# Expert FFNs on routed blocks of 256 rows, with the memory scan by itself between them

## The edit

The router's two choices of each token become places in a list per expert: `ranks` counts with matmuls on triangular and constant fp16 matrices, and GpSimd scatters the normalised rows (272 floats, with weights and token number) to those lists in DRAM with 8 indirect DMAs per tile. When all 8 tiles are routed, `tables` works out which expert each of the 39 blocks of 256 rows belongs to (9,984 rows for 8,192 choices; the count is fixed). A block is loaded, transposed, run through one expert whose index is a register, scaled, and added to the DRAM rows with two indirect DMAs, each block's adds waiting for those of the block before. The shared expert stays dense, tile by tile. The 8 steps of the scan run between the first FFN's blocks and the rest, with nothing else beside them; the last step has no constant matmuls any more (the start has 60 in place of 44). The apply steps are interleaved with the shared expert of the second FFN, and its 39 blocks come last. The loops are unrolled.

```diff
+ROWS = B * S
+BT = 256
+SUB = BT // 128
+NB = 2 * ROWS // BT + E - 1
+DUMP = BT
+XW = 272
+C_W, C_T = D, D + E
+NXG, NYB = 4, 4
+LIST = BT + ROWS
...
+            def load_blocks(ph):
+                for k in range(2):
+                    event, value = scattered(ph, NM - 2 + k)
+                    eng.wait_ge(event.sem, value)
+                eng.wait_ge(z_ld.sem, z_ld.at(0))
+                eng.wait_ge(tab_v.sem, tab_v.at(ph))
+                for b in range(NB):
+                    o = ph * NB + b
+                    row = eng.value_load(rowi[0:1, b:b + 1], min_val=0, max_val=E * LIST - BT)
+                    if b >= NXG:
+                        eng.wait_ge(bx_ps.sem, bx_ps.at(o - NXG))
+                        eng.wait_ge(bi.sem, bi.at(o - NXG))
+                    src = xg_rows[bass.ds(row, BT), :].rearrange("(s p) x -> p s x", s=SUB)
+                    eng.dma_start(xg[:, b % NXG, :, :], src).then_inc(xg_ld[b % NXG].sem, 16)
...
+            def scatter(ph, t):
+                pool.wait_ge(row_ok.sem, row_ok.at(ph * NM + t))
+                event = sc[t % 2]
+                for k in range(2):
+                    for j in range(NT):
+                        pool.indirect_dma_start(
+                            out=xg_rows[:, :],
+                            out_offset=bass.IndirectOffsetOnAxis(ap=sidx[:, t % 2, k, j:j + 1], axis=0),
+                            in_=xrow[:, t % 2, j, :], in_offset=None).then_inc(event.sem, 16)
+            def add_blocks(ph):
+                for h, s in ((ph, t) for t in range(NM)):
+                    event, value = stored(h, s)
+                    pool.wait_ge(event.sem, value)
+                for b in range(NB):
+                    o = ph * NB + b
+                    if o > 0:
+                        pool.wait_ge(y_add.sem, y_add.at(o - 1))
+                    for s in range(SUB):
+                        pool.wait_ge(by.sem, by.at(o, s + 1))
+                        pool.indirect_dma_start(
+                            out=targets[ph][:, :],
+                            out_offset=bass.IndirectOffsetOnAxis(ap=oidx[:, b, s:s + 1], axis=0),
+                            in_=yb[:, b % NYB, s, :], in_offset=None,
+                            compute_op=ALU.add).then_inc(y_add.sem, 16)
...
+            def blocks(ph):
+                def turn(b):
+                    o = ph * NB + b
+                    pe.wait_ge(xg_ld[b % NXG].sem, xg_ld[b % NXG].at(ph * ((NB - 1 - b % NXG) // NXG + 1) + b // NXG))
+                    if b >= 2:
+                        pe.wait_ge(bx_lo.sem, bx_lo.at(o - 2))
+                    for c in range(DC):
+                        for s in range(SUB):
+                            last = pe.transpose(ps_s[b % 2][:, c * BT + s * 128:c * BT + (s + 1) * 128],
+                                                xg[:, b % NXG, s, c * 128:(c + 1) * 128], ident)
+                    last.then_inc(bx_ps.sem, 1)
+                def hidden(b, e):
+                    o = ph * NB + b
+                    pe.wait_ge(bx_lo.sem, bx_lo.at(o))
+                    if b >= 2:
+                        pe.wait_ge(bg.sem, bg.at(o - 2))
+                    x_hi, x_lo = xgt[:, b % 2, 0, :, :], xgt[:, b % 2, 1, :, :]
+                    for c in range(IC):
+                        pairs = []
+                        for dc in range(DC):
+                            w = slice(dc * I + c * 128, dc * I + (c + 1) * 128)
+                            pairs += [(we_hi[:, e, w], x_hi[:, dc, :]), (we_hi[:, e, w], x_lo[:, dc, :]),
+                                      (we_lo[:, e, w], x_hi[:, dc, :])]
+                        products(ps_bh[b % 2][c // 2][:, (c % 2) * BT:(c % 2 + 1) * BT], pairs).then_inc(bm1.sem, 1)
+                def output(b, e):
+                    o = ph * NB + b
+                    pe.wait_ge(bhl.sem, bhl.at(o))
+                    if b >= 2:
+                        pe.wait_ge(by.sem, by.at(o - 2))
+                    h_hi, h_lo = hb[:, b % 2, 0, :, :], hb[:, b % 2, 1, :, :]
+                    for s in range(SUB):
+                        t = slice(s * 128, (s + 1) * 128)
+                        pairs = [(sh_h[0:64, :], b2hl[0:64, bass.ds(e * D, D)])]
+                        for c in range(IC):
+                            w = slice(DC * I + c * D, DC * I + (c + 1) * D)
+                            pairs += [(h_hi[:, c, t], we_hi[:, e, w]), (h_hi[:, c, t], we_lo[:, e, w]),
+                                      (h_lo[:, c, t], we_hi[:, e, w])]
+                        products(ps_y[b % 2][:, s * D:(s + 1) * D], pairs).then_inc(bm2.sem, 1)
+                def expert(b):
+                    return pe.value_load(expi[0:1, b:b + 1], min_val=0, max_val=E - 1)
+                guard((tab_v, tab_v.at(ph)), (acc_ok, acc_ok.at(ph * NM + NM - 1)))
+                now = expert(0)
+                turn(0)
+                turn(1)
+                hidden(0, now)
+                for b in range(NB):
+                    if b + 1 < NB:
+                        after = expert(b + 1)
+                        hidden(b + 1, after)
+                    if b + 2 < NB:
+                        turn(b + 2)
+                    output(b, now)
+                    now = after
...
-            wide = we_hi[:, 0, 0:512]
-            guard((id_h, id_h.at(0)))
-            keep_warm(ident_h[:, :], 44)
...
-            a = NM - 1
-            keep_warm(wide, 20)
-            ln_t(1, a)
-            project_kv(a)
...
+            for _ in range(60):
+                pe.matmul(ps_h[0][:, 0:128], ident_h[:, :], ident_h[:, :], start=True, stop=True)
...
+            for t in range(NM):
+                shared1(t)
+                ranks(t, ps_s[1])
+                if t + 1 < NM:
+                    ffn_t(t + 1, (lg_v, lg_v.at(t, 1)))
+                guard((b2_l, b2_l.at(0)))
+                shared2(t)
+                if t + 1 < NM:
+                    logits(t + 1)
...
+            blocks(0)
+            guard((y_add, y_add.at(NB - 1)))
+            for a in range(NM):
+                attn_t(a)
+                project(a, 0, 2 * D, lambda j: ps_s[j][:, :])
+                transposes(kn[:, :, :], ps_s[2:4], kt_ps, (k_ok, k_ok.at(a)), (p_s, p_s.at(a)))
+                w1_natural(a)
+                z(a, (mem_lo, mem_lo.at(a)))
+                h_t(a)
+                y(a)
+                gates(a)
+                dln_dyt(a)
+                dh(a)
+                dw1(a)
+                dw0(a)
+            attn_t(NM)
             project_q(NM)
-            dw0(a)
-            k_t(NM)
-            keep_warm(wide, 32, ps_y[1])
-            z_t(NM, (mem_lo, mem_lo.at(NM)))
-            keep_warm(wide, 14)
-            y(NM)
-            keep_warm(wide, 40)
-            ln_t(0, NM)
-            router(NM)
-            def apply_fill(M):
-                steps = apply_steps(M + 1)
-                return {2: [steps[0], lambda: weights_t(M)], 4: steps[1:2],
-                        5: [lambda: biases(M, (p_s, p_s.at(M + 1)))], 6: steps[2:3],
-                        8: [lambda: guard((b_ok, b_ok.at(M))), steps[3]], 10: steps[4:5],
-                        14: [lambda: ln_t(0, M + 1)], 15: [lambda: router(M + 1)]}
-            with pe.Fori(NM, 2 * NM - 1) as M:
-                experts(M, apply_fill(M))
-            M = 2 * NM - 1
-            experts(M, {2: [lambda: weights_t(M)], 5: [lambda: biases(M)]})
+            q_t(NM)
+            guard((mem_lo, mem_lo.at(NM)))
+            for t in range(NM):
+                a, o = NM + t, NM + t
+                z_t(a, (lg_v, lg_v.at(o - 1, 1)), (ln_lo[0], ln_lo[0].at(o - 1)))
+                if t > 0:
+                    shared1(o - 1)
+                    ranks(o - 1, ps_s[3])
+                y(a)
+                if t + 1 < NM:
+                    attn_t(a + 1, (h_ok, h_ok.at(a)), (ht_ok, ht_ok.at(a)), (x_att, x_att.at(t)))
+                    project_q(a + 1, (gelu_ok, gelu_ok.at(o - 1)))
+                if t > 0:
+                    shared2(o - 1)
+                ffn_t(o, (rk_ps, rk_ps.at(o - 1)), (slot_v, slot_v.at(o - 1)))
+                if t + 1 < NM:
+                    guard((ln_lo[0], ln_lo[0].at(o)))
+                    q_t(a + 1)
+                    guard((kt_ok, kt_ok.at(a + 1)))
+                logits(o)
+            o = 2 * NM - 1
+            shared1(o)
+            ranks(o, ps_s[3])
+            shared2(o)
+            blocks(1)
...
+            def blocks(ph):
+                def turned(b):
+                    o = ph * NB + b
+                    act.wait_ge(bx_ps.sem, bx_ps.at(o))
+                    if b >= 2:
+                        act.wait_ge(bm1.sem, bm1.at(o - 2))
+                    copy(xgt[:, b % 2, 0, :, :].rearrange("p c t -> p (c t)"), ps_s[b % 2][:, :], SX)\
+                        .then_inc(bx_hi.sem, 1)
+                def hidden(b):
+                    o = ph * NB + b
+                    for c in range(IC):
```

(218 more changed lines are left out.)

965 lines of the change are left out of this document (427 added, 538 removed).

## The program it belongs to

```python
def ffn(x):                      # x: (8*512, 256), called before and after the attention
    probs = softmax(x @ router_w + router_b)             # 8 experts
    topk_probs, topk_idx = top_k(probs, 2)
    weights = zeros.at[rows, topk_idx].add(topk_probs)   # 6 of 8 weights of a token are zero
    shared = gelu(x @ sw1 + sb1) @ sw2 + sb2             # hidden size 512
    h1 = gelu(einsum('td,edh->teh', x, rw1) + rb1)
    out = einsum('teh,ehd->ted', h1, rw2) + rb2
    return shared + einsum('ted,te->td', out, weights)

def step(carry, inp):            # attention: 8 chunks of 64 positions, one after the other
    mem, surp = carry
    grads = grad(loss_fn)(mem)   # loss of a two-layer memory (256 -> 512 -> 256) on the chunk
    clip = minimum(1 / (total_norm(grads) + 1e-6), 1)
    new_surp = eta * surp - grads * clip
    new_mem = beta * mem + new_surp

x = x + 0.5 * ffn(layernorm(x))
x = x + attn(layernorm(x))       # scan over the chunks, then the final memory applied to queries
x = x + 0.5 * ffn(layernorm(x))
```

## The kernel as it stood

| | |
|---|---|
| time, median of 3 | 2191.6 us |
| span of the profiled execution | 2190.5 us |
| PE busy | 2067.3 us (94%) |
| DVE busy | 1350.1 us (62%) |
| ACT busy | 1059.0 us (48%) |
| POOL busy | 152.6 us (7%) |
| chain that ended last | PE 77%, DVE 14%, issue 4%, ACT 4%, POOL 1% |
| low part, 128x512, DVE | 688 ns each |
| high part, 128x512, ACT | 620 ns each |
| gelu, 128x512, ACT | 688 ns each |
| `surprise` and `memory` updates, 128x2304, DVE | 2.62 us each |
| scaling of the gradients by the clip, 128x2304, DVE | 1.42 us |
| the two operations of the silu derivative, 128x2048, DVE | 2.28 and 2.29 us |
| low part of one expert's weights, 128x2048, DVE | 2.29 us |
| layer norm of a tile, DVE: statistics, aggregates, apply (4 each) | 0.41, 0.16, 0.41 us each |
| DMA traffic | 30.85 MB, no indirect DMA |

### Profiler output for the unedited kernel

The page is one execution under the profiler, slowest core; times in us unless marked ns, Lnnn a source line. Parts: engine busy times, 40 slices in busy tenths (PEclk is TensorE's granted clock), DMA queues, the critical chain, the costliest instruction groups (busy, mean ns, idle before and its releaser), DMA issues.

```text
span 2190.5 us, 37714 instructions
## 1 busy us (share of the span) xinstructions
PE 2067.3 (94%) x13898; PEld 1378.2 (63%) x13898; DVE 1350.1 (62%) x2956; ACT 1059.0 (48%) x1991; POOL 152.6 (7%) x217
## 2 busy tenths in 40 slices
PE   8999899999998999999986769999999999999999
PEld 5667566666565666666653436767676766666666
DVE  6767477486584783875745545556565555555554
ACT  6655355453553544545532235454545555555553
POOL 0001001001010010010010200000000000000000
PEclk9999999999999999999998889999999999999999
DMA  4200000000000000000000000000000000000000
GB/s 175 73 20 1 1 20 1 21 1 1 21 1 1 20 1 2 20 1 20 1 1 19 1 1 1 12 9 4 15 0 19 0 19 0 19 0 19 0 11 10
DMA packets 6746, 30.85 MB, mean 14 GB/s; under 512 B 736, under 2 KB 992, under 8 KB 5344
## 3 DMA queue, kind: packets, MB, share of 16 engines
q1 hardware_dynamic: 6480, 29.10, 3.8%
q10 hardware_dynamic: 144, 0.10, 0.0%
HBM read 20.81 MB, written 8.39 MB: 13 GB/s over the span
## 4 chain that ended last, share of the span: by engine, by line
PE 77%; DVE 14%; issue 4%; ACT 4%; POOL 1%; DVEq 0%; DMA 0%; ACTq 0%; POOLq 0%
PE ps_h L403 30%; PE ps_y L403 27%; PE ps_s L403 17%; DVE reg_e L1173 2%; PE ps_s L446 2%; DVE hl L943 1%; ACT gel L728 1%; DVE xt L975 1%; DVE d L1153 1%; DVE we_lo L943 1%; DVE d L1150 1%; DVE mem L1237 1%; DVE sur L1234 1%; ACT we_hi L703 1%; ACT reg_a L703 1%
## 5 line engine op out<-in xcount | busy, mean ns | idle before, releaser
L728 ACT ACTIVATE gel<-ps_h,cst 128x512 f32<-128x512 f32 x576 | 394.1, 688 | 535.8 <-PE ps_h L403 511.2
L403 PE MATMUL ps_y<-we_hi,hh 128*128 128x256 f16 x2304 | 628.2, 273 | 1.1 <-DVE xt L975 1.0
L403 PE MATMUL ps_y<-we_hi,hl 128*128 128x256 f16 x2304 | 628.0, 273 | 0.0
L403 PE MATMUL ps_y<-we_lo,hh 128*128 128x256 f16 x2304 | 628.0, 273 | 0.0
L943 DVE SCALAR_TENSOR_TENSOR hl<-gel,hh 128x512 f16<-128x512 f32 x576 | 378.9, 688 | 352.5 <-ACT hh L703 351.7
L403 PE MATMUL ps_h<-fx_hi,we_hi 128*128 (+1 forms) x1152 | 442.5, 384 | 23.5 <-ACT gel L728 12.7
L403 PE MATMUL ps_h<-fx_lo,we_hi 128*128 (+1 forms) x1152 | 440.7, 383 | 0.0
L403 PE MATMUL ps_h<-fx_hi,we_lo 128*128 (+1 forms) x1152 | 440.4, 382 | 0.0
L703 ACT ACTIVATE hh<-gel 128x512 f16<-128x512 f32 x576 | 342.9, 620 | 0.0
L975 DVE SCALAR_TENSOR_TENSOR xt<-ps_y,wacc,xt 128x256 f32 (+1 forms) x512 | 217.6, 476 | 192.5 <-PE ps_y L403 192.5
L403 PEld LDWEIGHTS ps_y<-we_hi,hh 128*128 128x128 f16 x2304 | 226.0, 98 | 36.3 <-issue 3.4
(11 more groups left out here) (209 smaller groups left out, 2130.4 us busy)
## 6 DMA issues: line engine op xcount, KB each, us to landing
reg_a<-w_experts SPq DMA_DIRECT2D x5, 1024.0 KB, 4.9
xt<-x_in SPq DMA_DIRECT2D x8, 512.0 KB, 3.5
reg_b<-w_experts SPq DMA_DIRECT2D x4, 1024.0 KB, 4.8
x_scratch<-xt SPq DMA_DIRECT2D x8, 512.0 KB, 2.6
xt<-x_scratch SPq DMA_DIRECT2D x8, 512.0 KB, 3.6
out<-xt SPq DMA_DIRECT2D x8, 512.0 KB, 2.6
mem<-mem_in SPq DMA_DIRECT2D x1, 1152.0 KB, 11.5
cst<-consts_in SPq DMA_DIRECT2D x1, 768.0 KB, 9.5
```

Of the source, the lines that this page charges most:

```text
L403: last = pe.matmul(out_ap, lhs, rhs, start=(n == 0), stop=(n == len(pairs) - 1))
L728: act.activation(gel[:, c, :], ps_h[c % 2][:, :], ACT.Gelu, scale=1.0 / (SX * SW), bias=cst[:, C_B1 + e * IC + c:C_B1 + e * IC + c + 1])\
```

## A guess before measuring

TensorE was taken to bound the kernel before. First FFN 505 us, apply stage 400 and second blocks 295 make 1200; eight exposed scan steps of 139 add 1112; with first loads 2330 us, range 2170 to 2490.

## On the chip

New time over old: 1.0181, so slower.

The changed kernel took 2231.8 us (median of 4 executions, 2226.2 to 2235.0) against 2191.3 us before: a ratio of 1.0181, 95% interval 1.0166 to 1.0195. It is slower by 40 us: clear of the noise, but within 2%. The profiled execution of the changed kernel is its fastest, 5.6 us under its median, so differences read from traces come out some 5 us smaller than differences of medians.

What follows compares the result with a forecast made beforehand.

Steps and rivals of the forecast that it cites:

- The main cause, as forecast: Scan: its chain, hidden in TensorE's dense tiles for seven of eight steps, becomes exposed eight times, 1112 us in all.
- the clock's term of the scan: Exposed scan steps: TensorE's clock at half speed adds up to 30 us a step; 25 taken, making 139 us.
- the lone step: Scan step not hidden in dense tiles in the kernel before: 102.5 us, the base for about 114 us a step.
- A second mis-sized term: Apply stage: 37 us of VectorE work a tile plus hand-overs, 48 us a tile, 400 us with its ends.
- Smaller terms: First FFN about 505 us, second set of blocks 295 us, a block 6.8 us, memory's load and first x tiles.
- The term for the derivative: Scan step: the silu derivative, now ahead of the transposed hidden layer, adds 4.6 us a step.
- The way to a faster result: Clock high in most of the scan: 116 us a step, blocks at 5.9 us, about 2060 us; faster at 0.19.

## Afterwards

### Why the prediction was right in direction and wrong in size

Forecast were 2330 us (2170 to 2490) and slower at 0.79. The kernel is slower, and 2231.8 us lie in the range, but the slowdown of 40 us is less than a third of the 139 us forecast, and at 1.8% it stays within the 2% that count as "same", to which the prediction gave 0.02. That the time lies in the range is luck: the two largest errors, 193 and 134 us, have opposite signs.

**The main cause, as forecast.** The change takes the chain of seven scan steps out from behind the experts' matmuls. With seven of eight steps left out of the changed kernel it took 1419.9 us instead of 2231.8, 116 us for each. Before, a tile with a hidden step took 148.2 us, 93.8 of them the nine experts, so a step cost at most 54.4 us there: exposing it, at 114.9 us, adds at least 60.4 us, 423 us for seven. That the difference is the cover and not the work was shown by one edit made to both: a norm by one TensorE matmul instead of GpSimd's all-reduce, 12.5 us shorter in each step, gained 29 us in the kernel before and 108 us in the changed one.

**Where the 34 us between the two spans come from.** Up to the scan's last update of the memory (1270.8 us before, 1405.9 after) the change loses 135 us. The routed experts' products were 64 x 10.42 = 667 us in the first FFN, and the 39 blocks with their tables and first load (205 to 474 us) are 269: 398 saved. The seven exposed steps take back 423, and the shared expert's tiles, 23.7 us each on a chain of router, layer norm, weight splits and matmuls where the dense tile paid 10.42, take back about 106. That is 131 of the 135. From there to the end it gains 101 us: the routed products, 667 us again, become 281 us of tables and blocks, 386 saved; all the rest, with the apply steps and the shared expert, took 253 us (919.7 - 667) and takes 538, 285 lost, a tile taking 66.0 us instead of 18.6 + 10.4. This split is arithmetic on the traces; only the scan's part and the scatters' part of the apply stage were tested.

**The step that failed: the clock's term of the scan.** To a chain of 114 us a step, taken from the lone step before, the prediction added 25 us for a TensorE clock near half speed, 139 us in all. The step is 114.9 us, though the granted clock over the scan was 0.71. Two things were wrong. The lone step's pieces already held most of the lowered clock (its projection took 7.42 us, against 7.61 in the changed kernel), so it was counted twice. All of TensorE's pieces on the chain add up to 47.3 us in the lone step, 3.5 of them for the query projection, and to 47.4 in an exposed one: by this estimate the clock took at most 3.6 us more of a step, not 25. And the largest piece, the 48 fp32 products of the weight gradients, 14.05 us, ran at a granted clock of 1.00 (2.4 GHz), right behind 24 products in which the clock had come up from 0.50 in the first step (6.63 us) and stood at 1.00 in the second (5.37 us). The 0.71 of the scan is a mix of the two levels, 1.2 and 2.4 GHz: 0.50 in the waits (594 to 610 us) and in the first microseconds of the products behind them (the projection, from 613.4 us), 1.00 at their end (619 to 621 us), so that much of the lower level falls where TensorE waits anyway. With matmuls on constants put into the scan's waits the clock was 0.92 and the kernel took 2210.5 us: 21 us less, not 200. This term alone overshot the scan by 193 us (8 x 24.1).

**A second mis-sized term hid the first.** The apply stage was put at 48 us a tile and 400 in all; it took 66.0 us a tile and 534. VectorE's work (252 us of 535) was not what set it. The tile's work is one chain through four engines, and GpSimd had eight scatter issues, 9.9 us from the first start to the last end, ahead of an inverse root that this chain waits for. With the scatters behind the roots a tile took 59.1 us and the kernel 2176.5 us. The other 11 us were not isolated. The clock may be part of them: it was 0.73 in this stage, and the prediction had put nothing for it here.

**Smaller terms.** The first FFN took 474 us instead of 505 and the last stretch 281 instead of 295; 38 of these 45 us are the blocks, put at 6.8 us and taking 6.31. With the scan (-193), the apply stage (+134) and these (-31, -14), and about 2 us less for the loads, the span of 2224 us is 106 us below the forecast.

**The term for the derivative** ahead of the transposed hidden layer, 4.6 us a step, was 2 us too high: moved back behind the gate products it gave 2.8 us a step, 23 us in all, since it then stretched GpSimd's small inverse root from 1.01 to 3.05 us. The lone step's 102.5 us already held that long root (3.06 us), which the new order removes. These 2 us hid part of what the clock did add, and the chain of 114 us came out right.

**The way to a faster result** that the prediction named, a step of 116 us because the clock stays high, had its step time come true without its premise. The 2060 us did not follow, because the apply stage it kept at 400 us took 534, and a block it put at 5.9 us took 6.31 (32 us over both sets).

### What to carry to other kernels

Work saved on the engine that bounds a stage is worth only what remains after the chain that it covered comes to light: measure the covered chain by itself, end to end, before moving it, and compare it with what it costs while covered (here 115 against at most 54 us a step). Once a chain is exposed, the short latencies in it (a reduction over partitions, DMA issues that an engine has to make ahead of a tiny operation) cost most of their time in every round (here 12.5 us of the norm, 6.9 us of the 9.9 us of issues), and the cheap cures lay there rather than in the clock. Ask of each move what the moved work will then run beside: here 2 of 4.6 us came back as a slower GpSimd instruction. A stage's time taken from a trace already includes the clock that it ran at; add nothing for the clock unless the pieces themselves show full speed.

### What the runs showed of the hardware that was not expected

- Raising the granted clock from 0.71 to 0.92 over the scan by matmuls on constants shortened a step by 1.8 us: TensorE sat idle for 6.8 us while the layer norm ran, and the clock was 0.50 for the eight transposes and the first 4 us of the projection behind it.
- In the kernel before, a wait of some 13 us for GpSimd's all-reduce left the projection behind it at a granted clock of 0.72 and 7.42 us; with that wait gone it ran at 1.00 and took 5.37 us.
- GpSimd's all-reduce of one column over 128 partitions shows 0.40 us busy, but with 5.7 us ahead of it and 7.3 us behind it in which the engine waited for nothing that the profile shows; a matmul on ones and a copy did the same 12.5 us faster a step.
- Four VectorE operations on 128x256 took 1.80 us each on average (L1329, with GpSimd's gradient products beside them), and 0.48 us in a like form elsewhere (L1269), in both kernels. No run took GpSimd's work away from beside them.
- A GpSimd operation on 128x4 took 3.05 us instead of 1.01 when it started 0.10 us behind a VectorE operation on 128x2048 with two inputs in SBUF.
- 24 products of 256 columns whose stationary operand is addressed by a register took 2.62 us, 0.109 us each as in the kernel before, and 26 whose moving operand is took 3.26 us, 0.125 us each; why was not looked into. Neither the 78 indirect adds of each FFN (1.55 us each to issue) nor the DMA queues at half load held the blocks up.
